# Attention units of 512 key columns: block 3 alone, blocks 2 and 0 together, block 1 of two batches

**Trace summary.** How to read it: one execution, slowest core, us unless ns; L and a number is a source line. 1 busy time by engine, 2 the same in 40 slices (tenths; PEclk the granted TensorE clock), 3 DMA queues, 4 the chain that set the end, 5 groups by cost and what they waited for, 6 DMA issues and landing times. The chain is left out here.

```text
span 2208.7 us, 46539 instructions
## 1 busy us (share of the span) xinstructions
PE 1987.9 (90%) x16730; PEld 1480.8 (67%) x16730; DVE 1136.2 (51%) x3399; ACT 962.4 (44%) x2533; POOL 601.9 (27%) x911
## 2 busy tenths in 40 slices
PE   6999999988999999699988976998899999959995
PEld 3477777755677777466655655884567776749995
DVE  5388882275888833200015555117578883343333
ACT  1388882145888832111112331214588883211111
POOL 2022220067111104411115343115711111343331
PEclk9999999999999999799998986999999999979997
DMA  3174523000633221333221563631010004131114
GB/s 111 34 231 148 164 83 101 0 10 1 186 117 117 60 78 35 106 110 109 100 86 65 158 188 110 207 127 51 1 42 22 21 12 154 41 126 49 49 47 131
DMA packets 158563, 197.93 MB, mean 90 GB/s; under 512 B 15443, under 2 KB 132142, under 8 KB 158348
## 3 DMA queue, kind: packets, MB, share of 16 engines
q1 hardware_dynamic: 146732, 168.83, 24.7%
q0 software_dynamic: 11616, 26.26, 3.3%
HBM read 120.33 MB, written 88.64 MB: 95 GB/s over the span
## 5 line engine op out<-in xcount | busy, mean ns | idle before, releaser
L1017 ACT ACTIVATE att_pr<-all_h,att_nmax 128x128 f32<-128x128 f32 (+3 forms) x768 | 420.9, 552 | 41.7 <-DVE att_nmax L968 41.7
L1083 PEld LDWEIGHTS att_t_ps<-all_ident,att_pr 64*128 64x128 f32 x3840 | 162.6, 138 | 103.7 <-issue 48.4
L1279 PE MATMUL out_y_ps<-outw_wo,mem_qt 128*128 128x256 f32 x768 | 180.0, 388 | 0.0
L1083 PE MATMUL att_t_ps<-all_ident,att_pr 64*128 64x64 f32 x3840 | 169.6, 223 | 10.4 <-DVE att_pt L979 10.3
L1981 PE MATMUL exp_f_h_ps<-exp_f_xs_t,cw_f_w 128*128 128x512 f32 (+1 forms) x512 | 173.1, 498 | 1.5 <-DVE exp_f_xs_t L2019 1.5
L1993 PE MATMUL exp_f_y_ps<-cw_f_w,exp_f_hid 128*128 128x256 f32 x768 | 168.4, 379 | 0.0
L979 DVE COPY att_pt<-att_t_ps 128x1024 f32<-128x1024 f32 (+2 forms) x168 | 166.5, 991 | 0.0
L1279 PEld LDWEIGHTS out_y_ps<-outw_wo,mem_qt 128*128 128x128 f32 x768 | 145.5, 194 | 25.2 <-issue 6.2
L1993 PEld LDWEIGHTS exp_f_y_ps<-cw_f_w,exp_f_hid 128*128 128x128 f32 x768 | 144.8, 190 | 19.5 <-issue 0.5
L2049 ACT ACTIVATE exp_f_hid<-exp_f_h_ps 128x512 f32<-128x512 f32 (+1 forms) x128 | 62.4, 490 | 216.5 <-PE exp_f_h_ps L1981 213.5
L2202 PEld LDWEIGHTS til_f_ab_ps<-til_f_xs_t,til_f_now 128*128 128x128 f32 x1248 | 147.6, 194 | 5.2 <-DVE til_f_xs_t L2269 3.2
(11 more groups left out here) (402 smaller groups left out, 3941.7 us busy)
## 6 DMA issues: line engine op xcount, KB each, us to landing
sorted_c<-all_zero SPq DMA_DIRECT2D x8, 2056.0 KB, 13.5
sorted_f<-all_zero SPq DMA_DIRECT2D x8, 2056.0 KB, 11.2
cw_f_w<-in_L_ffn_w_dram SPq DMA_DIRECT2D x16, 1024.0 KB, 8.5
cw_f_w<-in_L_ffn_W_dram SPq DMA_DIRECT2D x12, 1024.0 KB
band<-rev SPq DMA_DIRECT2D x2, 4096.0 KB, 18.5
tw_f_wab<-in_L_ffn_w_dram SPq DMA_DIRECT2D x2, 4096.0 KB, 19.7
com_f_rows<-expert_f SPq DMA_DIRECT2D x12, 512.0 KB, 6.5
tw_c_xs<-sorted_c SPq DMA_DIRECT2D x39, 128.5 KB
```

Source lines behind the costliest of these rows:

```text
L1017: nc.scalar.activation(pr[u % 4][:, hh, at], sc[u % 4][:, hh, at], ACT.Exp, scale=-1.0, bias=nmax[:, b + k, q, h:h + 1], accum_out=rsum[:, ...
L1083: last = nc.tensor.transpose(t_ps[e % 2][:, half, (q + 1) * (n * hh + k) + kb, :], pr[u % 4][d, hh, at:at + P], c.ident[d, d])
L1279: nc.tensor.matmul(y_ps[b % 2][:, q, :], c.out_t[:, p, P * at:P * (at + 1)], wo[:, p, :], start=(p == 0), stop=False)
```

**Starting point.**

| what | value |
|---|---|
| time, median of 3 runs | 2209.53 us (2209.43 to 2210.51) |
| span of the profiled execution | 2208.7 us |
| TensorE matmul, VectorE, ScalarE busy over the span | 90%, 51%, 44% |
| reduction on VectorE for 512, 384, 256, 128 columns (600 to 700 us) | 749, 616, 481, 348 ns |
| exponential on ScalarE for 512, 384, 256, 128 columns | 713, 605, 497, 390 ns |
| read of the accumulator behind each, VectorE, ScalarE | 83, 190 ns |
| copy of a transposed tile of 1024, 768, 512 columns, VectorE | 1220, 953, 685 ns |
| the same for 1024, 768 columns, ScalarE | 1024, 811 ns |

**Task.**

```python
sim  = einsum('bhid,bjd->bhij', q, k) + bias       # 4 x 16 x 512 x (512 + null)
sim  = where(causal, -max, sim)                    # queries see keys up to themselves
sim  = where(mask,  sim, -max)
attn = softmax(sim, axis=-1)
out  = einsum('bhij,bjd->bhid', attn, v)           # then out @ Wo and a layernorm
```

**Patch.** Each unit now has 512 key columns per head, as a list of (block, batch) parts. A pair has four groups: block 3 of the four batches (four units of one part); blocks 2 and 0 of batches 0 and 1 (two units of two parts); block 1 of the four batches (two units of two parts); blocks 2 and 0 of batches 2 and 3 (two units). Each part has its own mask matmul, where units of two batches had one for both. Copies alternate between ScalarE and VectorE by the unit's number. The biases are loaded in the order of blocks 3, 2, 0, 1.

```diff
-    ORDER = KEY_ORDER
-    TOGETHER = (2, 2, 1, 1)
-    NG = HP * QT
+    PER_PAIR = len(GROUPS)
+    NG = HP * PER_PAIR
     ROUND = QT * B
-    units = [(B * (QT * i + j) + b, i, q, b, TOGETHER[q]) for i in range(HP) for j, q in enumerate(ORDER) for b in range(0, B, TOGETHER[q])]
+    WIDE = S // P
+    units = [(PER_PAIR * i + g, i, unit) for i in range(HP) for g, (_, group_units) in enumerate(GROUPS) for unit in group_units]
...
         def taken_by_vector(u):
 
-            _, _, q, b, n = units[u]
-            return q == 0 or b // n % 2 == 1
+            return u % 2 == 1
...
-                for hh in range(2):
-                    d = slice(DH * hh, DH * (hh + 1))
-                    bank = 2 * u + hh
-                    if bank >= 3:
-                        pe.wait_ge(s_read, items((bank - 3) // 2, (bank - 3) % 2))
-                    nc.tensor.matmul(s_ps[bank % 3][:, 0:keys * n].rearrange("p (b n) -> p b n", b=n), c.ones_b[d, :], c.kmask[d, b:b + n, 0:keys],
-                                     start=True, stop=False)
-                for k in range(n):
-                    tok = slice(S * (b + k) + P * q, S * (b + k) + P * (q + 1))
+                _, i, _ = units[u]
+                parts = parts_of(u)
+                for k, (q, b, first) in enumerate(parts):
                     for hh in range(2):
                         d = slice(DH * hh, DH * (hh + 1))
-                        last = nc.tensor.matmul(s_ps[(2 * u + hh) % 3][:, keys * k:keys * (k + 1)], c.qt[d, i, tok], c.kt[d, b + k, 0:keys],
-                                                start=False, stop=(k == n - 1))
-                        if k == n - 1:
+                        bank = 2 * u + hh
+                        if k == 0 and bank >= 3:
+                            pe.wait_ge(s_read, items((bank - 3) // 2, (bank - 3) % 2))
+                        nc.tensor.matmul(s_ps[bank % 3][:, P * first:P * (first + q + 1)], c.ones_b[d, :], c.kmask[d, b, 0:P * (q + 1)],
+                                         start=(k == 0), stop=False)
+                for k, (q, b, first) in enumerate(parts):
+                    tok = slice(S * b + P * q, S * b + P * (q + 1))
+                    for hh in range(2):
+                        d = slice(DH * hh, DH * (hh + 1))
+                        last = nc.tensor.matmul(s_ps[(2 * u + hh) % 3][:, P * first:P * (first + q + 1)], c.qt[d, i, tok], c.kt[d, b, 0:P * (q + 1)],
+                                                start=False, stop=(k == len(parts) - 1))
+                        if k == len(parts) - 1:
                             last.then_inc(s_ready, 1)
...
-KEY_ORDER = (0, 3, 1, 2)
+KEY_ORDER = (3, 2, 0, 1)
+GROUPS = [(slice(3, QT * B, QT), [[(3, b)] for b in range(B)]),
+          (slice(0, 2 * QT, 2), [[(2, b), (0, b)] for b in (0, 1)]),
+          (slice(1, QT * B, QT), [[(1, b), (1, b + 1)] for b in (0, 2)]),
+          (slice(2 * QT, QT * B, 2), [[(2, b), (0, b)] for b in (2, 3)])]
```

More of the change, by code:

```diff
@@ L808, in attention @@
     cosine = l != 0
-    ORDER = KEY_ORDER
-    TOGETHER = (2, 2, 1, 1)
-    NG = HP * QT
+    PER_PAIR = len(GROUPS)
+    NG = HP * PER_PAIR
     ROUND = QT * B
-    units = [(B * (QT * i + j) + b, i, q, b, TOGETHER[q]) for i in range(HP) for j, q in enumerate(ORDER) for b in range(0, B, TOGETHER[q])]
+    WIDE = S // P
+    units = [(PER_PAIR * i + g, i, unit) for i in range(HP) for g, (_, group_units) in enumerate(GROUPS) for unit in group_units]
     NU = len(units)
-    last_of = [max(u for u in range(NU) if units[u][0] // B == G) for G in range(NG)]
+    first_of = [min(u for u in range(NU) if units[u][0] == G) for G in range(NG)]
+    last_of = [max(u for u in range(NU) if units[u][0] == G) for G in range(NG)]
     group_after = {u: G for G, u in enumerate(last_of)}
@@ L857, in turn_of_sums, with parts_of @@
             return turn_number["sums", G]
+        def parts_of(u):
+            out, at = [], 0
+            for q, b in units[u][2]:
+                out.append((q, b, at))
+                at += q + 1
+            return out
+        before = [0]
+        for _, _, unit in units:
+            before.append(before[-1] + 2 * len(unit))
         def item(u, hh, k):
-            first, _, _, _, n = units[u]
-            return 2 * first + n * hh + k + 1
+            return before[u] + len(units[u][2]) * hh + k + 1
         def items(u, hh):
-            return item(u, hh, units[u][4] - 1)
+            return item(u, hh, len(units[u][2]) - 1)
         def turned_tile(e, blocks):
@@ L872, in pt_and_turned, with place @@
         def pt_and_turned(u):
-            _, _, q, _, n = units[u]
-            blocks = 2 * n * (q + 1)
-            return pt[u % 4][:, 0:P * blocks].rearrange("p (c n s) -> p c n s", n=2, s=DH), turned_tile(turn_of(u), blocks)
+            return pt[u % 4][:].rearrange("p (c n s) -> p c n s", n=2, s=DH), turned_tile(turn_of(u), 2 * WIDE)
         def group(G):
-            return G // QT, ORDER[G % QT]
+            return G // PER_PAIR, GROUPS[G % PER_PAIR][0]
         def group_ap(tile, G):
-            i, q = group(G)
-            return tile[:, :, q, 2 * i:2 * i + 2]
+            i, tiles = group(G)
+            return tile[:].rearrange("p b q h -> p (b q) h")[:, tiles, 2 * i:2 * i + 2]
+        def place(G, q, b):
+            _, tiles = group(G)
+            return (QT * b + q - tiles.start) // tiles.step
         def taken_by_vector(u):
-            _, _, q, b, n = units[u]
-            return q == 0 or b // n % 2 == 1
+            return u % 2 == 1
         @block.sync
@@ L904, in _ @@
                 elif i:
-                    for q in ORDER:
+                    for q in KEY_ORDER:
                         for hh in range(2):
@@ L936, in spread, with select_for @@
                 pool.tensor_tensor(group_ap(c.p_null, G), group_ap(c.p_null, G), group_ap(rinv, G), ALU.mult).then_inc(null_out, 1)
+            def select_for(G):
+                for q in sorted({q for unit in GROUPS[G % PER_PAIR][1] for q, b in unit if b == 0}, key=KEY_ORDER.index):
+                    select(G // PER_PAIR, q)
             for G in range(3):
-                select(*group(G))
+                select_for(G)
             for u in range(NU + 2):
@@ L945, in _ @@
                     if group_after[u] + 3 < NG:
-                        select(*group(group_after[u] + 3))
+                        select_for(group_after[u] + 3)
                 if u - 2 in group_after:
@@ L953, in largest @@
             def largest(u):
[L954 to L960, removed]
+                G, i, _ = units[u]
+                if causal_select:
+                    for q, b, _ in parts_of(u):
+                        if b == 0:
+                            dve.wait_ge(bias_ready, 2 * (QT * i + KEY_ORDER.index(q) + 1))
+                elif u == first_of[PER_PAIR * i]:
+                    dve.wait_ge(bias_loaded[i % 2][0], 32 * (i // 2 + 1))
                 for hh in range(2):
@@ L965, in largest @@
                         dve.wait_ge(p_ready, items(u - 4, hh))
-                    for k in range(n):
-                        at = slice(keys * k, keys * (k + 1))
+                    for q, b, first in parts_of(u):
+                        at = slice(P * first, P * (first + q + 1))
                         nc.vector.tensor_tensor_reduce(sc[u % 4][:, hh, at], s_ps[(2 * u + hh) % 3][:, at], bias_ap(i, q, hh), -1.0,
-                                                       c.nsn[:, b + k, q, h:h + 1], ALU.add, ALU.min,
-                                                       nmax[:, b + k, q, h:h + 1]).then_inc(s_read, 1)
+                                                       c.nsn[:, b, q, h:h + 1], ALU.add, ALU.min,
+                                                       nmax[:, b, q, h:h + 1]).then_inc(s_read, 1)
             def take_pt(u):
@@ L989, in put_out @@
                 dve.wait_ge(pv_done, last_of[G] + 1)
-                nc.vector.tensor_tensor(c.out_t[:, i, :].rearrange("p (b q s) -> p b q s", b=B, q=QT)[:, :, q, :],
+                nc.vector.tensor_tensor(c.out_t[:, i, :].rearrange("p (t s) -> p t s", s=P)[:, tiles, :],
                                         o_ps[:], rb_sb[:], ALU.mult).then_inc(out_ready, 1)
@@ L1007, in exponentials @@
             def exponentials(u):
-                first, i, q, b, n = units[u]
-                keys = P * (q + 1)
+                _, i, _ = units[u]
                 for hh in range(2):
                     h = 2 * i + hh
-                    for k in range(n):
+                    for k, (q, b, first) in enumerate(parts_of(u)):
                         a.wait_ge(s_read, item(u, hh, k))
@@ L1015, in exponentials @@
                             a.wait_ge(turned, 2 * (turn_of(u - 4) + 1))
-                        at = slice(keys * k, keys * (k + 1))
-                        nc.scalar.activation(pr[u % 4][:, hh, at], sc[u % 4][:, hh, at], ACT.Exp, scale=-1.0, bias=nmax[:, b + k, q, h:h + 1],
```

(25 more changed lines are left out.)

**After the run.** New time over old: 0.9917, so faster.

The changed kernel takes 2190.97 us (median of 4 runs, 2189.62 to 2192.66) against 2209.48 us before on the same chip: 18.5 us less, a ratio of 0.9917, 95% interval 0.9905 to 0.9929. The profiled execution has a span of 2189.1 us against 2208.7.

A forecast was written before the change was run, and what follows sets the result against it. The prediction took TensorE to bound the three attention stages; its terms, -7 - 3 - 10 + 4 + 5 = -11 us, led from 2209.53 to 2198.5 us, with a range of 2183 to 2214.

The forecast's parts named there:

- TensorE is the bound: In the three attention stages, TensorE was claimed to set the pace, busy 59.17 of 60 us in mid-stage.
- Two value bursts a pair fewer: On TensorE in attention: two fewer fixed parts near 0.15 us save 0.30 us a pair, 7 us in all.
- the transposes' bursts: On TensorE in attention: fewer bursts of transposes may give half as much again as the value bursts, 3 us.
- The once-per-pair wait of 0.41 us: TensorE idles for a VectorE copy while short block-0 units pass; with equal units that may vanish, 10 us.
- new stalls of 0.2 us: Six of ten units bunch four reductions and four exponentials on VectorE and ScalarE: 0.2 us a pair, 5 us added.
- Mask matmuls, +4 us: On TensorE in attention: eight added mask matmuls a pair, 192 in all, at 20 ns each, cost 4 us.

**Why the prediction was right, and where its sum was off.**

The forecast was faster, 2198.5 us (2183 to 2214), by 11 us; the time is 2190.97, 18.5 us less than before.

**Main cause: TensorE paces the attention, and with ten full units per pair of heads instead of twelve unequal ones it changes between kinds of matmul less often and loses less at one wait for a VectorE copy.** A steady pair takes 28.57 us instead of 29.32. Of the 0.75 us, 0.46 are bursts (matmuls of one kind in a row): the value bursts take 10.26 us a pair instead of 10.58, the transposes 5.64 instead of 5.78, for the same matmuls. The other 0.29 are the wait, net of a lag that is left in its place. When the ten units were kept, and in two steps per pair the 16 transposes and 16 value passes were issued as 8 and 8 in turn, 10.5 us of the 18.5 came back (2201.50 us).

- *TensorE is the bound.* Right. TensorE is busy 60.00 of 60 us in the changed kernel. With 1.10 us of extra work per pair on VectorE the kernel took 2192.83 us, so VectorE's saved copies were not the gain.
- *Two value bursts a pair fewer, 7 us; the transposes' bursts, 3 us.* Right: 0.32 x 24 = 7.7 and 0.14 x 24 = 3.4 us. The fixed part sits at the changes between the shapes that the records give as 64*128 (masks, scores, transposes) and 128*64 (values). Sixteen transposes take 0.58 us when values follow (646.66 - 646.08) and 0.49 when more transposes follow (652.04 - 651.55), so some 0.09 us lies at the change into values. Value bursts of 8, 12 and 16 passes take 0.59, 0.81 and 1.03 us, a fixed 0.15 us with the change back. Together 0.24 us per value burst; two per pair are 0.48, where 0.46 was gained. In the split steps an added pair of bursts cost 0.30 us, since transposes right behind values took longer (8 of them 0.40 us, against 0.34). The Trainium skill, "TensorEngine Tiling (Array Packing)", section "Key Properties", says that changing the tiling mode drains TensorE. The trace agrees that the fixed time lies at those changes; that a drain is what fills it no run here shows by itself.
- *The once-per-pair wait of 0.41 us goes, 10 us; new stalls of 0.2 us, 5 us.* The net was near, both halves were too small. The stretch of scores before the wait was 0.58 us too long, not only its idle 0.41. In its place a lag is left: two of the four score bursts of units of blocks 2 and 0 take 0.92 us and two, where the transposes of a group's sums have just gone through, 1.00 (654.64 - 653.64); against 0.65 + 0.25 for the parts apart before, that is 0.29 us a pair by the sums over five pairs. Net -0.29, 7 us, where the sum had 5. The wait comes from the sums' tile taking one of the two transpose banks between two units, so that the next unit needs a copy which stands behind four reductions on VectorE. VectorE got no faster there: from the sums' transposes to the next unit's it is 2.60 us in both kernels (657.75 - 655.15 before, 654.64 - 652.04 after). But before, a value burst of 8 passes (0.59 us) lay in between; now it is always 16 (1.03 us), so TensorE has some 2.5 us of work for that time instead of 2.0. Two other assignments of the copies with the old units did not remove the wait: with block 0's copies shared between the engines the kernel took 2209.06 us, with block 3's swapped 2219.78. That the longer burst alone covers it is read from the timeline, not tried apart.
- *Mask matmuls, +4 us.* The term that was wrong in kind. An extra instruction was priced from the slope of the value passes, though what counted here is columns. Four masks of 384 and 128 columns take 0.23 us, two of 512 take 0.22: 0.01 us a pair, 0.2 us in all.
- *The order of blocks.* With the order alone changed and the twelve old units the kernel took 2208.16 us, so the order gains nothing. With the new groups and order but blocks 2 and 0 in units of their own it took 2225.91 us: the new grouping and order are good only with the fused units.

With the measured terms the forecast's sum is -7.7 - 3.4 - 13.9 + 0.2 + 7.0 = -17.8 us, where it had -7 - 3 - 10 + 4 + 5 = -11. The steady pairs give 18.0 us. That this meets the 18.5 measured is in part chance, a balance of smaller things. By the two profiles the time from a stage's first to its last value matmul fell by 21.2 us over the three stages, the pipeline's filling (first mask to first value) rose by 7.2, and the remaining 5.6 us less lie outside the three attentions. Of those, 1.3 us is the time to the very first matmul, which scattered between 16.05 and 17.82 us over eight profiles. The rest is not attributed: reckoned in the same way, that time outside scattered between 1473 and 1484 us over the eight profiles, and in that of the kernel before it is the longest.

**What to carry to other kernels.**

Where TensorE is the bound and alternates short bursts of different array shapes, count the changes: here the same matmuls in fewer, longer bursts were faster, by 0.23 us for each value burst less, and most of that price could be read beforehand from bursts of different lengths. Price an added matmul that stands next to its like by its columns first: here four narrow masks took 0.23 us and two wide ones 0.22. When units share few banks, look where a small tile (here the sums) takes a turn, since the copy just before it can become the one that TensorE waits for; here more TensorE work in that gap hid most of the wait.

**What the hardware showed that was not expected.**

Starting a stage with the largest units was dear while TensorE's clock was low. In the last attention the filling took 1605.4 - 1586.2 = 19.2 us after the change, against 1617.0 - 1602.2 = 14.8 before. Windows of the kernel before, from 2 us ahead of its first mask (the number behind GpSimd's is the granted clock, 0.50 being 1.2 GHz and 1.00 2.4 GHz):

```profile
1600.00:1605.00 5.00, 2.83 (x22) 1.98 (x22) 1.18 (x8) 2.04 (x6) 0.00 (x0) 0.50 0.35 105
1605.00:1610.00 5.00, 4.10 (x18) 1.80 (x17) 2.60 (x12) 3.25 (x16) 0.41 (x2) 0.67 0.00 2
1610.00:1615.00 5.00, 4.15 (x47) 2.76 (x43) 4.68 (x14) 3.81 (x11) 0.49 (x1) 1.00 0.01 3
```

And of the changed kernel:

```profile
1574.00:1579.00 5.00, 2.06 (x16) 1.83 (x17) 3.24 (x5) 3.33 (x4) 3.96 (x2) 0.98 0.01 3
1579.00:1584.00 5.00, 2.50 (x12) 2.10 (x11) 1.37 (x1) 1.02 (x1) 3.66 (x3) 0.50 0.00 0
...
1589.00:1594.00 5.00, 4.12 (x11) 1.77 (x12) 2.50 (x8) 3.04 (x8) 0.00 (x0) 0.50 0.00 2
1594.00:1599.00 5.00, 4.57 (x30) 3.01 (x29) 2.86 (x8) 2.00 (x5) 0.07 (x1) 0.50 0.00 0
1599.00:1604.00 5.00, 3.72 (x58) 3.32 (x57) 4.03 (x14) 5.00 (x16) 0.35 (x2) 0.98 0.01 3
```

The clock fell behind a stretch at the end of the stage before in which TensorE was busy 2.06 of 5 us. In the changed kernel the scores, of 512 columns at first, then run at 1.2 GHz for some 13 us after the first mask; before, small block-0 units filled most of the slow time, and the clock rose some 6 us after. By the two fillings this took about 4 us of the gain back in that stage.

The changed kernel with a small first unit was not tried, but the kernel before with the new order alone shows the order's share. There this filling took 1619.4 - 1601.7 = 17.7 us, 2.9 more than with the small units first, and its first 13 us passed at 1.2 GHz too. In the first attention of the changed kernel, where the clock stayed at 2.4 GHz, the filling took 117.7 - 102.8 = 14.9 us with the largest units first. The window of the order alone, then that of the first attention:

```profile
1601.70:1614.70 13.00, 11.60 (x46) 5.70 (x48) 5.72 (x16) 5.26 (x13) 0.21 (x1) 0.50 0.13 41
```

```profile
102.80:117.70 14.90, 11.16 (x124) 7.80 (x124) 10.54 (x34) 12.77 (x35) 2.64 (x11) 1.00 1.01 278
```

Over the eight profiles, the filling of the last attention took 14.8 to 15.1 us where block 0 came first and 17.3 to 19.2 where block 3 did.
